# First two chunks' weights loaded through GpSimd's queue

### Which function is being tuned?

```python
# r_x0, r_x: (2048, 128); W: (256, 128, 128); b: (256,), all float32
outer = x0[:, :, None] * x[:, None, :]
out = jnp.einsum('bfp,ofp->bo', outer, W) + b
return out[:, :, None]
```

### Which lines change?

The first of the four w_first loads (the weights of chunks 0 and 1) leaves SP's program and is the only instruction of a new program on GpSimd. Size, destination and semaphore are the same; SP's later loads keep their order.

```diff
                 if u > 0:
                     load_unit(sync, x_rot[:, j, first:last], x_quarters, x_halves, u)
-                if u == 0:
-                    load_first_w(sync, 0)
                 if u == 2:
                     load_first_w(sync, 1)
...
+        @block.gpsimd
+        def _(pool):
+
+            load_first_w(pool, 0)
```

### Where does the old version spend its time?

The page is one execution under the profiler, slowest core; times in us unless marked ns, Lnnn a source line. Parts: engine busy times, 40 slices in busy tenths (PEclk is TensorE's granted clock), DMA queues, the critical chain, the costliest instruction groups (busy, mean ns, idle before and its releaser), DMA issues.

```text
span 706.4 us, 7734 instructions
## 1 busy us (share of the span) xinstructions
PE 702.6 (99%) x3085; PEld 577.4 (82%) x3085; DVE 610.3 (86%) x315; ACT 280.9 (40%) x177; POOL 0.2 (0%) x4
## 2 busy tenths in 40 slices
PE   9999999999999999999999999999999999999998
PEld 5888888888888888888888888888888888888886
DVE  6999999989888888888988889888898988888851
ACT  4544444334433343344334433443334334433431
POOL 0000000000000000000000000000000000000000
PEclk9999999999999999999999999999999999999999
DMA  9920202021020200202002020020100201000003
GB/s 342 372 90 30 90 23 72 25 83 35 30 89 0 89 30 30 89 0 89 30 30 89 13 76 30 30 89 30 59 30 30 89 30 59 30 30 0 1 1 119
DMA packets 11816, 44.16 MB, mean 63 GB/s; under 512 B 1440, under 2 KB 1696, under 8 KB 9888
## 3 DMA queue, kind: packets, MB, share of 16 engines
q1 hardware_dynamic: 10944, 42.60, 17.2%
q10 hardware_dynamic: 864, 1.44, 0.6%
HBM read 41.94 MB, written 2.10 MB: 62 GB/s over the span
## 4 chain that ended last, share of the span: by engine, by line
PE 99%; ACT 0%; issue 0%
PE acc L411 97%; PE acc L497 2%; PE acc L443 1%; ACT x_rot L282 0%
## 5 line engine op out<-in xcount | busy, mean ns | idle before, releaser
L225 ACT CAST zh<-z 128x2048 fp32r<-128x2048 f32 x120 | 229.9, 1916 | 381.7 <-PE acc L411 348.8
L302 DVE TENSOR_TENSOR zl<-z,zh 128x2048 fp32r<-128x2048 f32 x120 | 275.1, 2292 | 72.4 <-ACT zh L225 72.4
L294 DVE TENSOR_TENSOR z<-x_rot 128x2048 f32<-128x2048 f32 x120 | 274.6, 2288 | 0.0
L411 PE MATMUL acc<-zh,wh 128*128 128x512 f32 x994 | 266.5, 389 | 0.0
L411 PE MATMUL acc<-zh,wl 128*128 128x512 f32 x994 | 266.1, 389 | 0.0
L411 PE MATMUL acc<-zl,wh 128*128 128x512 f32 x994 | 246.9, 389 | 0.0
L411 PEld LDWEIGHTS acc<-zh,wh 128*128 128x128 f32 x994 | 186.4, 188 | 39.4 <-issue 0.7
L411 PEld LDWEIGHTS acc<-zh,wl 128*128 128x128 f32 x994 | 186.6, 188 | 38.7
L411 PEld LDWEIGHTS acc<-zl,wh 128*128 128x128 f32 x994 | 186.6, 188 | 38.7
L329 DVE TENSOR_TENSOR wl<-w_raw,wh 128x1024 fp32r<-128x1024 f32 (+1 forms) x34 | 39.4, 1159 | 0.0
L216 ACT CAST wh<-w_raw 128x1024 fp32r<-128x1024 f32 (+1 forms) x34 | 34.0, 999 | 4.4 <-DMA w_raw<-w_first 4.4
(11 more groups left out here) (9 smaller groups left out, 14.9 us busy)
## 6 DMA issues: line engine op xcount, KB each, us to landing
x_rot<-x_rows SPq DMA_DIRECT2D x15, 1024.0 KB, 4.8
w_raw<-w_pieces SPq DMA_DIRECT2D x30, 512.0 KB, 3.3
x_rot<-x_halves SPq DMA_DIRECT2D x13, 512.0 KB, 11.7
x_rot<-x_quarters SPq DMA_DIRECT2D x9, 256.0 KB, 5.3
w_raw<-w_first SPq DMA_DIRECT2D x4, 256.0 KB, 5.4
out_t<-x_rot ACTq DMA_DIRECT2D x4, 256.0 KB, 2.5
out_t<-x_rot SPq DMA_DIRECT2D x3, 256.0 KB, 2.5
x_rot<-x_quarters ACTq DMA_DIRECT2D x1, 256.0 KB, 3.6
```

Of the source, the lines that this page charges most:

```text
L225: nc.scalar.copy(zh[:, j % RING, :], z[:, j % RING, :]).then_inc(zh_ready, 1)
L294: nc.vector.tensor_tensor(z[:, j % RING, :], x0_rot[:, slot, :], x_rot[:, j, :], ALU.mult).then_inc(z_ready, 1)
L302: nc.vector.tensor_tensor(zl[:, j % RING, :], z[:, j % RING, :], zh[:, j % RING, :].bitcast(f32), ALU.subtract).then_inc(zl_ready, 1)
L411: return nc.tensor.matmul(acc[:, h, cols(n)], wj, zz[:, j % RING, cols(n)], start=start, stop=stop)
```

### How long did it take before?

| what | value |
|---|---|
| time, median of 3 runs | 708.65 us (707.99 to 708.95) |
| the profiled execution: time, span | 708.21 us, 706.4 us |
| TensorE matmuls | 702.6 us (99% of the span), 3085 instructions |
| VectorE | 610.3 us (86%) |
| ScalarE | 280.9 us (40%) |
| GpSimd | 0.2 us (0%), 4 instructions |
| chain that ended last | TensorE 99% |

### What was predicted before the run?

TensorE was taken to bound the kernel from first matmul to nearly its last. 708.65 us plus 0.55 (+0.75 for later weights, less about 0.2 for the earlier second unit) gave 709.2 us, between 708.2 and 711.4 8 times in 10.

### What happened to the run time?

Run time stayed within half a per cent, up by 0.15%.

The changed kernel takes 708.9 us (median of 22 runs, 708.34 to 712.63) against 708.39 us (22 runs, 707.88 to 708.95). The ratio is 1.0015 with a 95% interval of 1.0009 to 1.0022: slower by a little, inside 0.2%.

What follows compares the result with a forecast made beforehand.

Steps and rivals of the forecast that it cites:

- the sum (+0.55 us): Whole kernel: +0.75 us for the weights' later landing, less about 0.2 us for the earlier second unit, added to 708.65 us.
- Nothing to gain ahead of 5.1 us: Start of TensorE's matmul stream: first product's data stay on their queue and the warm-up lasts to 5.20 us.
- An earlier x for the second unit: Opening, SP queue: one issue of 0.42 us less, x up to about 0.45 us earlier than 6.19; gain at most 0.3 us.
- A landing of the weights near 5.8 us: First weights' load on GpSimd: issue expected one to two microseconds slower, against a slack of 0.25 us; costs +0.75 us.
- GpSimd could issue 0.45 us earlier than SP's second place: First weights' load: GpSimd could issue it some 0.45 us earlier than SP did, though its route had no row.
- Every microsecond of delay is one more for the whole stream: First weights' landing: each microsecond beyond the slack of 0.25 us adds one microsecond to the whole matmul stream.
- The way to the slower side: Opening: weights near 7.5 us, TensorE idle over 2 us, some matmuls at 442 ns against 228; about 712 us; slower 0.26.

### Why was the prediction right, and where its steps were off?

The forecast was 709.2 us (708.2 to 711.4), most likely within 0.2% and leaning slower. Measured were 708.9 us and a ratio of 1.0015 (interval 1.0009 to 1.0022). The main cause is the landing of the first weights: 4.82 us before, 5.35 to 5.86 us in the six traces in which GpSimd's queue loads them, so that TensorE, done with its warm-up at 5.2 us (4.5 in one trace), stands idle ahead of its first real matmul. Thirteen of the 22 runs lie 0.35 us above the kernel before at the mean; the other nine lie 0.7 to 3.9 us above the mean of those. In the one such high time that a trace shows, this is because TensorE, behind the gap, works off its first float32 matmuls at 0.85 us each in place of 0.43: two executions of the changed kernel that started them at 5.81 and 5.83 us took 710.61 and 708.44 us.

That the sum (+0.55 us) came so near the median (+0.51) is in part luck: the landing was about as late as forecast, but for another reason than the one given, the nine high runs put the means 1.14 us apart, and in no trace does the delay pass on one for one, as the steps show.

- *Nothing to gain ahead of 5.1 us, since the warm-up and the first product end there.* Right.
- *An earlier x for the second unit (the second piece of work) gains up to 0.3 us, since TensorE waits 0.29 us for it at 6.94 us.* Mis-sized: 0.24 of the 0.29 us stands between any two weight loads at that pace. The load at 6.94 came 0.05 us late, and the next one, at 7.32, was back on the step of 0.43 (6.46 + 2 x 0.43), so nothing was to be had. The second unit's x did come earlier, by 4.74 us in place of 6.19, and the lowest run is 0.46 us above the lowest of the kernel before.
- *A landing of the weights near 5.8 us.* Right in size (5.35, and 5.65 to 5.86 in five other traces), wrong in reason. The prediction put it down to an issue on GpSimd that is one to two microseconds slower, for which it had no row; no run shows that. The issue began 0.06 us later than SP's and took 0.24 us longer. Through ScalarE's queue, issued at the old time, the same load landed at 6.03 us, and on SP's own queue, with only the second unit's x put ahead of it, at 5.73 us. So the lateness comes without GpSimd, wherever SP's queue sends the second unit's x without the weights ahead of it: that x, which is not urgent, then landed ahead of the weights, which are. That the loads slow each other by sharing the DMA engines is argued from their load alone (share 0.98, 355 GB/s from 2.4 to 5.4 us in the changed kernel).
- The Trainium skill ("DMA: Bandwidth & Descriptors", section "Issuing engines are not separate DMA queues") says that loads of all issuing engines run on the same 16 DMA engines and interleave, and that more issuers only save issue time. The traces agree: SP's queue was relieved of an issue of 0.42 us, and the weights landed 0.5 to 1.0 us later.
- *GpSimd could issue 0.45 us earlier than SP's second place.* Wrong: its load was issued at 1.24 us, where SP's had been at 1.18, and SP's first load is issued at 0.75.
- *Every microsecond of delay is one more for the whole stream.* This step failed, in both directions. A start at 5.83 us (0.76 us later than the 5.07 of the kernel before) gave a time of 708.44 us, only 0.23 above the traced execution of the kernel before (708.21), and its twelve float32 matmuls were done 0.30 us later than there (10.65 against 10.35), since in the trace of before the first matmul still ran at the warm-up's pace (weight loads at 5.07 and 6.03 us, then every 0.43) and in that later start none did. And the start at 5.81 us gave 710.61, which is 2.40 above it.
- *The way to the slower side: weights at about 7.5 us, TensorE back at the warm-up's pace, about 712 us.* Right that float32 matmuls at the warm-up's pace make the slower side, but the condition was set too far off: the slow pace came with weights at 5.70 us and 0.60 us of idle time. And in that execution no matmul shows TensorE going back to the slow pace: all ten warm-up matmuls had run at it (4.43 us), and so did the first ones behind the gap. That late data are not needed is shown by the kernel before with its warm-up cut from 10 matmuls to 6 and no load touched: 709.48 us (709.14 to 710.97) and four matmuls at about 0.85 us behind the gap. With the changed kernel's warm-up cut to 7 the median was 711.2 us, and there the trace does show a return: full pace at first behind the gap, then a granted clock of 0.50 from 8 to 9 us. With the warm-up lengthened to 16 no run was above 709.68 us.
- The Trainium skill ("TensorE: Matmul & The Clock Gate", section "What's actually happening") says that TensorE's clock has a half rate and a full one, that the half rate is where it starts from, and that activity releases it. The traces agree: 512 columns take 0.43 us in the warm-up and 0.23 us in the stream, and the granted clock reads 0.50 from 8 to 9 us and 1.00 from 11 to 12 us in the changed kernel with a warm-up of 7.

What stays open: only one high time of the changed kernel is in a trace, so for the others the slow pace is inferred. GpSimd's load with the second unit's x held back on SP's queue was not tried, so how much of the lateness GpSimd's own later and longer issue adds is not known. The shorter warm-ups open a gap and leave out work at once, so the runs do not tell the two apart. Nor do the runs say why one execution with such a gap runs at full pace and the next at half.

### What carries over to other kernels?

A queue of its own need not bring an urgent load sooner: here it let a less urgent load past (weights at 5.35 us in place of 4.82, the second unit's x by 4.74 in place of 6.19), so look at the order of the landings and not of the issues. Where a warm-up is sized to end as the first data land, a delay of less than a microsecond there can cost more than it lasts: weights 0.9 us later came with 2.4 us in one traced execution, as TensorE ran its first matmuls at half pace, and with 0.2 us in another. Read all times and not the median alone: here the lowest runs of both kernels differ by 0.46 us and the highest by 3.7.

### What did the runs show of the hardware?

- TensorE's rise to its full pace comes at another time in each execution of the same program: in one execution of the changed kernel the last warm-up matmuls already ran at twice the pace, in another the pace doubled only at about 10 us. It can also fall again after work has begun: with a warm-up of 7 matmuls and 2.09 us of idle time behind it, the first float32 matmuls ran at full pace, and the granted clock fell behind them (0.56 from 7 to 8 us, 0.50 from 8 to 9).
- The record of the granted clock does not always show the lower level. In the execution that took 710.61 us it reads 1.00 from 5 to 11 us, while five matmuls took twice their time; the steps between weight loads show it. Nor does it show the slow warm-up: it reads 1.00 from 0 to 5 us in the kernel before, where 512 columns took 0.43 us.
- GpSimd's program reached its only load at 1.24 us, 0.5 us behind SP's first, and the issue took 0.66 us against 0.42; from issue to landing it took 4.1 to 4.6 us, against 4.8 us for the same load through ScalarE's queue and 3.6 us through SP's in the kernel before.
